# First two score units of each row tile turned by crossbar DMA, GpSimd's sums traded for a subtraction

## The chip, the cores and the metric

One core of a Trainium2 chip runs the whole kernel. The metric is the device time of the program in microseconds, taken over several runs; one further execution was profiled, and its rows are read below.

## What is computed

A graph-attention layer with a residual and a layer norm, for 4096 rows of 128 features (f32) and an adjacency of 4096 x 4096 int32 whose entries are 0 or 1:

```python
hw = hidden[None, :, :] * W[:, None, :]
e = jnp.einsum('knd,md->knm', hw, hidden) + b[:, None, None]
e = jax.nn.leaky_relu(e, negative_slope=0.2)
alpha = jnp.where(adj == 1, e[0], neg)          # heads 1 to 3 answer to adj == 2, 3, 4
alpha = jax.nn.softmax(alpha, axis=-1)
x = _layernorm(x + alpha @ hidden, axis=-1)
```

So for each tile of 128 rows: scores against all 4096 rows, a mask, a leaky relu, a softmax over 4096 columns, a product with the 4096 x 128 features, the residual, and the norm.

## The kernel before, in words

The 4096 rows are 32 tiles of 128. The 4096 columns of a tile are worked in 8 **units** of 512 (g = 0 to 7) for TensorE, and in 4 **quarters** of 1024 (c = 0 to 3) for the other engines. Every engine has its own program, written out by hand as a loop over pairs of tiles (`pair(j)`) with 16 steps r; eight steps, here called **slots** s0 to s7, are one tile. In a slot an engine runs each of its `do_...` functions in the order of its `pair`, and each function finds, from a fixed lag, which tile and which unit or quarter it has in this slot. Nothing is planned at run time: an engine does its list in order and stops at the semaphore waits. "Tile i" is the tile whose scores TensorE makes in these eight slots.

What the lags give, for the engines that matter here:

- TensorE (lines 421 to 534), per slot: scores of one unit of tile i (three f16 matmuls of 512 columns into `score_ps`, L438, L439, L447; a quarter's first unit waits until VectorE has read the quarter two before it), the transposes of one unit of `probs` (four 128 x 128 f32 blocks through the identity into `trans_ps`, L489), and the mix of one unit (four blocks, `probT_hi` against [low | high | ones] parts of x, L516, and `probT_lo` against the high part and the ones, L518, summed in one PSUM bank). Transposes run 13 slots behind the scores, the mix 15 slots behind.
- ScalarE (lines 615 to 704): `do_high` rounds a transposed unit to f16 with the scale 4096 (L675, every slot), `do_relu` makes the kink part of the leaky relu of a quarter (L646, s1, s3, s5, s7), `do_exp` the exponential in place (L664, s0, s2, s4, s6), `do_norm` the output (L687, s7).
- VectorE (lines 780 to 982): `do_low` subtracts the rounded part from a transposed unit (L788, every slot, one slot behind its transposes), `do_masked` adds the mask to a quarter of scores and keeps the row maximum (L835: c = 0, 1, 2 of tile i in s2, s4, s6, c = 3 of the tile before in s0), `do_last_leaky` adds the kink part to quarter 3 (L848, s3), `do_max` and `do_tail` are one-column work, the residual and the statistics (L862 to L869, L881 to L904; the residual in s7).
- GpSimd (lines 321 to 377), in order for tile i: `leaky` of quarter 0 (L336), the mask of quarter 0 of the next tile (L330), `leaky` 1, the deviation (L341, L344), mask 1, `leaky` 2, mask 2, the kept maximum (L353), mask 3.
- SyncE (lines 268 to 294): one load of 2 MB of adjacency per tile, two tiles ahead, and one store of a finished tile. The set-up also has `do_x_low` on VectorE (L752), a subtraction with both operands in SBUF, of which two fall into the first tiles.

The pair of lines that sets the order around the change:

```python
part = probs[:, off % 2, N - HALF:N]
nc.vector.tensor_tensor(part, part, relu[:, 1, :], ALU.add).then_inc(last_leaky_ready, 1)
```

Of the kernel before, what the change touches and what calls it, by code (L numbers as in the profile page):

```python
# [23 lines left out]

# [4 lines left out]
P = 128  # L29
# [10 lines left out]
TINY_SUM = 1e-30  # L40
FLAG_SCORE = 1e15
FLAG_PART = 32768.0
UNITS = 8


def graph_attention(nc, x_d, adj_d, w_d, b_d, out_d):
# [7 lines left out]
    HALF = 2 * BANK  # L54
    QUARTERS = N // HALF
# [8 lines left out]
    with ctx:  # L64
# [20 lines left out]
        probT_lo = sb("probT_lo", [P, 4, BANK], f16)  # L85
        ident = sb("ident", [P, P], f32)
# [55 lines left out]
        adj_begun = [sem(f"adj_begun{s}") for s in range(2)]  # L142
# [3 lines left out]
        adj_loaded = [sem(f"adj_loaded{s}") for s in range(2)]  # L146
# [5 lines left out]
        last_leaky_ready = sem("last_leaky_ready")  # L152
# [4 lines left out]
        probs_ready = sem("probs_ready")  # L157
        transposed = sem("transposed")
# [62 lines left out]

        def over_pairs(eng, pair, peeled, drained=2):
# [27 lines left out]
        LAST_LEAKY_LAG = 11  # L250
# [4 lines left out]
        OFFSET_LAG = MIX_LAG + 16  # L255
# [12 lines left out]
        def _(sp):  # L268
            n = TILES // QUARTERS
            for c in range(QUARTERS):  # L270
                sp.dma_start(x[:, n * c:n * c + n, :], x_rows[:, n * c:n * c + n, :]).then_inc(x_loaded[c], 16)
                if c == 1:
                    sp.dma_start(adj[:, 0, 0:N // 2], adj_tiles[:, 0, 0:N // 2]).then_inc(adj_begun[0], 16)
            sp.dma_start(adj[:, 0, N // 2:N], adj_tiles[:, 0, N // 2:N]).then_inc(adj_loaded[0], 16)
            sp.dma_start(adj[:, 1, 0:N // 2], adj_tiles[:, 1, 0:N // 2]).then_inc(adj_begun[1], 16)
            sp.dma_start(adj[:, 1, N // 2:N], adj_tiles[:, 1, N // 2:N]).then_inc(adj_loaded[1], 16)
# [3 lines left out]
            def pair(j):  # L280
                for s in range(2):
                    i = 2 * j + s
                    if exists(i) and not first(i, 2):
                        sp.wait_ge(mask_ready, QUARTERS * i - QUARTERS)
                        sp.dma_start(adj[:, s, :], adj_tiles[:, bass.ds(i, 1), :]).then_inc(adj_loaded[s], 16)
# [4 lines left out]
            def store(k, s):  # L290
                sp.wait_ge(norm_ready, k + 1)
                sp.dma_start(out_tiles[:, bass.ds(k, 1), :], normed[:, s, :]).then_inc(stored[s], 16)

            over_pairs(sp, pair, peeled=3, drained=3)
# [15 lines left out]
        def _(pool):  # L310
# [10 lines left out]
            def make_mask(i, s, c):  # L321
                cols = slice(HALF * c, HALF * c + HALF)
                if first(i, 2) and c < 2:
                    pool.wait_ge(adj_begun[s], 16)
                elif c == 0 or first(i, 2):
                    pool.wait_ge(adj_loaded[s], 8 * (i - s) + 16)
# [6 lines left out]
            def leaky(i, s, c):  # L333
                part = probs[:, s, HALF * c:HALF * c + HALF]
                pool.wait_ge(relu_ready, QUARTERS * i + c + 1)
                nc.gpsimd.tensor_tensor(part, part, relu[:, c % 2, :], ALU.add).then_inc(leaky_ready, 1)  # L336

# [65 lines left out]
        def _(pe):  # L403
# [71 lines left out]
            def transposes(j, r):  # L475
                off, g = back_t(j, r, T_LAG)
                i = 2 * j + off
                if not exists(i):
                    return
                if first(i) and g in (0, 2):  # L480
                    pe.wait_ge(xT_split, 3 + g // 2)
                    pe.wait_ge(xwT_split, 3 + g // 2)
                if g % 2 == 0:
                    pe.wait_ge(probs_ready, QUARTERS * i + g // 2 + 1)
                if g >= 3 or not first(i):
                    pe.wait_ge(low_ready, UNITS * i + g - (2 if g >= 3 else 4 if g == 2 else 1))
                for k in range(BLOCKS):
                    m = g * BANK + k * P
                    last = nc.tensor.transpose(trans_ps[:, g % 3, P * k:P * k + P], probs[:, off % 2, m:m + P],  # L489
# [3 lines left out]
            def mix(j, r):  # L493
                off, g = back_t(j, r, MIX_LAG)
                i = 2 * j + off
                if not exists(i) or g == 0:
                    return
                if g == 1:
# [566 lines left out]
```

## Time and profile before

| what | value |
|---|---|
| time, median of 3 runs | 500.37 us (499.34 to 500.56) |
| the profiled execution's own time | 499.57 us |
| its span, first to last instruction | 497.7 us |
| granted TensorE clock, mean | 0.996 of full speed |
| busy: TensorE, ScalarE, VectorE, GpSimd | 94%, 89%, 84%, 77% of the span |

The span leaves out 1.87 us around the program. A row of the timeline has the start, the duration, the engine, the line of the kernel, the operation with its operands, and in brackets the idle time before it with what ended it. A recorded duration reaches a little past the start of the next instruction of its engine, so what one instruction costs in a row of them is the distance from start to start.

### The profile page before, as it was taken

How to read it: one execution, taken by the hardware profiler on the slowest of the kernel's cores; microseconds unless marked ns; L12 is line 12 of the kernel's file. 1: busy time of each engine (PE TensorE's matmuls, PEld its weight loads, DVE VectorE, ACT ScalarE, POOL GpSimd, SP SyncE). 2: the span in 40 equal slices, each digit the busy share in tenths (PEclk: the TensorE clock that was granted, in tenths of full speed). 3: DMA queues.
4: the chain of work that ended last, by engine and by line, in shares of the span. 5: the costliest groups of instructions: out<-in, count | busy, mean ns of one | idle time of the engine just before them, and what ended most of it. 6: DMA issues, size and time to landing. Idle time of an engine off the chain costs nothing.

```text
span 497.7 us, 12917 instructions
## 1 busy us (share of the span) xinstructions
PE 467.0 (94%) x3891; PEld 358.0 (72%) x3891; DVE 419.0 (84%) x859; ACT 440.9 (89%) x559; POOL 382.6 (77%) x327
## 2 busy tenths in 40 slices
PE   5968899999999999999999999999999999999973
PEld 4435667777777777777777777777777777777763
DVE  3988878898888889989888898888888988888883
ACT  4777889999999999999999999999999999999982
POOL 1656878888789888888888888879888888898710
PEclk9999999999999999999999999999999999999998
DMA  7962334443334444433344444333444433330000
GB/s 229 365 250 63 127 157 171 175 173 107 117 134 170 174 169 174 157 121 101 147 174 174 169 174 154 103 124 146 174 174 169 174 134 120 120 153 5 6 7 16
DMA packets 14353, 71.52 MB, mean 144 GB/s; under 512 B 1792, under 2 KB 9984, under 8 KB 9984
## 3 DMA queue, kind: packets, MB, share of 16 engines
q1 hardware_dynamic: 13664, 71.31, 39.5%
q8 instruction: 8, 0.13, 0.1%
q10 hardware_dynamic: 672, 0.00, 0.1%
q14 instruction: 9, 0.07, 0.0%
HBM read 69.21 MB, written 2.10 MB: 143 GB/s over the span
## 4 chain that ended last, share of the span: by engine, by line
issue 47%; POOL 33%; PE 9%; DVE 3%; ACT 3%; POOLq 2%; DMA 2%; DVEq 0%; SPq 0%; ACTq 0%
POOL mask L330 18%; POOL probs L336 12%; PE work_ps L516 2%; PE work_ps L489 2%; DMA x<-in_x 2%; POOL var_eps L341 1%; PE work_ps L518 1%; DVE probs L835 1%; PE work_ps L411 1%; POOL row_max L353 1%; ACT probT_hi L675 1%; ACT probs L664 1%; ACT relu L646 1%; POOL rstd L344 1%; DVE probT_lo L788 1%
## 5 line engine op out<-in xcount | busy, mean ns | idle before, releaser
L336 POOL TENSOR_TENSOR probs<-probs,relu 128x1024 f32<-128x1024 f32 x93 | 220.3, 2369 | 68.2 <-ACT relu L646 66.2
L516 PE MATMUL work_ps<-xparts,probT_hi 128*128 128x257 f16 x1024 | 196.0, 274 | 5.8 <-DVE probT_lo L788 3.1
L788 DVE SCALAR_TENSOR_TENSOR probT_lo<-work_ps,probT_hi 128x512 f16<-128x512 f32 x256 | 175.1, 684 | 24.9 <-ACT probT_hi L675 19.5
L518 PE MATMUL work_ps<-xparts,probT_lo 128*128 128x129 f16 x1024 | 184.0, 218 | 0.0
L675 ACT ACTIVATE probT_hi<-work_ps 128x512 f16<-128x512 f32 x256 | 151.9, 593 | 27.1 <-PE work_ps L489 15.7
L489 PEld LDWEIGHTS work_ps<-ident,probs 128*128 128x128 f32 x1024 | 126.5, 140 | 54.1 <-issue 4.4
L489 PE MATMUL work_ps<-ident,probs 128*128 128x128 f32 x1024 | 153.6, 273 | 5.5 <-ACT probs L664 5.0
L330 POOL TENSOR_SCALAR mask<-adj 128x1024 bf16<-128x1024 int32 x128 | 135.9, 1063 | 17.7 <-DMA adj<-in_adj 15.3
L664 ACT ACTIVATE probs<-probs,shift 128x1024 f32<-128x1024 f32 x128 | 146.2, 1142 | 1.9 <-DVE shift L816 1.7
L646 ACT ACTIVATE relu<-probs,relu_bias 128x1024 f32<-128x1024 f32 x124 | 141.7, 1143 | 2.2 <-DVE chunk_max L835 1.5
L835 DVE CUSTOM_DVE_ANT_0 probs<-score_ps,mask,chunk_max 128x1024 f32<-128x1024 f32 x93 | 118.4, 1273 | 0.0
L516 PEld LDWEIGHTS work_ps<-xparts,probT_hi 128*128 128x128 f16 x1024 | 98.9, 97 | 19.3 <-DVE y L892 3.5
L518 PEld LDWEIGHTS work_ps<-xparts,probT_lo 128*128 128x128 f16 x1024 | 100.5, 98 | 2.6
L438 PE MATMUL score_ps<-xT_hi,xwT_hi 128*128 128x512 f16 x248 | 94.0, 379 | 5.2 <-DVE chunk_max L835 4.0
L447 PE MATMUL score_ps<-xT_hi,xwT_lo 128*128 128x512 f16 x248 | 94.0, 379 | 0.0
L439 PE MATMUL score_ps<-xT_lo,xwT_hi 128*128 128x512 f16 x248 | 93.9, 379 | 0.0
L447 PEld LDWEIGHTS score_ps<-xT_hi,xwT_lo 128*128 (+1 forms) x248 | 24.2, 98 | 29.4
L848 DVE TENSOR_TENSOR probs<-probs,relu 128x1024 f32<-128x1024 f32 x31 | 37.7, 1215 | 0.0
L835 DVE CUSTOM_DVE_ANT_0 probs<-score_ps,mask 128x1024 f32<-128x1024 f32 x31 | 37.6, 1214 | 0.0
L904 DVE TENSOR_SCALAR offset<-mean_var,rstd 128x1 f32<-128x1 f32 x32 | 6.8, 213 | 33.5 <-POOL rstd L344 33.5
L438 PEld LDWEIGHTS score_ps<-xT_hi,xwT_hi 128*128 (+1 forms) x248 | 23.8, 96 | 13.3 <-DVE chunk_max L835 7.4
L687 ACT ACTIVATE normed<-y,offset,rstd 128x128 f32<-128x128 f32 x32 | 15.8, 493 | 11.1 <-DVE offset L904 10.9
(66 smaller groups left out, 205.8 us busy)
## 6 DMA issues: line engine op xcount, KB each, us to landing
adj<-in_adj SPq DMA_DIRECT2D x30, 2048.0 KB, 7.7
adj<-in_adj SPq DMA_DIRECT2D x4, 1024.0 KB, 10.5
x<-in_x SPq DMA_DIRECT2D x4, 512.0 KB, 10.5
out<-normed SPq DMA_DIRECT2D x32, 64.0 KB, 1.5
w_col<-in_L_gnn_W ACTq DMA_DIRECT2D x1, 2.0 KB, 4.7
b_all<-in_L_gnn_b ACTq DMA_DIRECT2D x1, 2.0 KB, 7.2
```

What stands on the lines that cost most here:

```text
L330: nc.gpsimd.tensor_scalar(mask[:, s, cols], adj[:, s, cols], -1.0, BIG, ALU.add, ALU.mult).then_inc(mask_ready, 1)
L336: nc.gpsimd.tensor_tensor(part, part, relu[:, c % 2, :], ALU.add).then_inc(leaky_ready, 1)
L438: nc.tensor.matmul(out, xwT_hi[:, rows], xT_hi[:, cols], start=True, stop=False)
L447: nc.tensor.matmul(out, xwT_lo[:, rows], xT_hi[:, cols], start=False, stop=True)\
L489: last = nc.tensor.transpose(trans_ps[:, g % 3, P * k:P * k + P], probs[:, off % 2, m:m + P], ident[:, :])
L516: nc.tensor.matmul(mixed_ps[:, 0:2 * D + 1], hi, xparts[:, m, 0:2 * D + 1], start=(m == 0), stop=False, skip_group_check=True)
L518: last = nc.tensor.matmul(mixed_ps[:, D:2 * D + 1], lo, xparts[:, m, D:2 * D + 1], start=False, stop=(m == TILES - 1), skip_group_check=True)
L646: nc.scalar.activation(relu[:, c % 2, :], probs[:, off % 2, HALF * c:HALF * c + HALF], ACT.Relu, bias=relu_bias[:, :], scale=KINK).then_in ...
L664: nc.scalar.activation(part, part, ACT.Exp, bias=shift[:, s:s + 1], scale=1.0 / SCORE_SCALE).then_inc(probs_ready, 1)
L675: nc.scalar.activation(probT_hi[:, g % 4, :], trans_ps[:, g % 3, :], ACT.Copy, scale=PROB_SCALE).then_inc(high_ready, 1)
L788: nc.vector.scalar_tensor_tensor(out=probT_lo[:, g % 4, :], in0=trans_ps[:, g % 3, :], scalar=PROB_SCALE, in1=probT_hi[:, g % 4, :], op0=A ...
L835: nc.vector.tensor_tensor_reduce(out=probs[:, s, HALF * c:HALF * c + HALF], in0=score_ps[:, c % 2, :], in1=mask[:, s, HALF * c:HALF * c + ...
```

## The change

Of each tile's eight units, the first two (columns 0 to 1023) are no longer transposed by TensorE. ScalarE rounds the quarter to f16 before it is turned (`turn_high`), GpSimd subtracts that from the f32 quarter (`turn_low`), and SyncE issues one crossbar DMA transpose for each of the two parts. TensorE mixes these two units last instead of first. The factor 4096 moves from the rounding of each unit into the shift of the exponential. GpSimd makes two of the four leaky sums instead of three, VectorE two (quarters 2 and 3, in s1 and s3) instead of one. The adjacency of a tile is loaded as four quarters. The residual and the offset move two slots later (s1) and one slot later (s0).

```diff
+TURNED = 2
+UNITS_T = UNITS - TURNED
+    EARLY = 2
-        LAST_LEAKY_LAG = 11
+        LATE_LEAKY_LAG = 9
-        OFFSET_LAG = MIX_LAG + 16
+        TURN_HIGH_LAG = EXP_LAG + 1
+        TURN_MIX_LAG = MIX_LAG + UNITS
+        Y_LAG = TURN_MIX_LAG + TURNED
+        OFFSET_LAG = 32
...
@@ sync
+            def turn_high(i, s):
+                if not first(i, 2):
+                    sp.wait_ge(mixed, UNITS * i - UNITS)
+                    settled(sp)
+                sp.wait_ge(turn_high_ready, i + 1)
+                settled(sp)
+                sp.dma_start_transpose(turned_hi[:, s, :, :], turn_hi[:, s, :]).then_inc(high_turned[s], 16)
...
-                        sp.wait_ge(mask_ready, QUARTERS * i - QUARTERS)
-                        sp.dma_start(adj[:, s, :], adj_tiles[:, bass.ds(i, 1), :]).then_inc(adj_loaded[s], 16)
+                    for c in range(QUARTERS):
+                        if exists(i + 2):
+                            sp.wait_ge(mask_ready, QUARTERS * i + c + 1)
+                            settled(sp)
+                            load_adj(i + 2, s, c)
+                        if c == 2 and exists(i - 1):
+                            turn_high(i - 1, 1 - s)
+                    if exists(i - 1):
+                        turn_low(i - 1, 1 - s)
...
@@ gpsimd
+            def turn_low(i, s):
+                pool.wait_ge(turn_high_ready, i + 1)
+                if not first(i, 2):
+                    pool.wait_ge(low_turned[s], 8 * (i - s))
+                settled(pool)
+                nc.gpsimd.tensor_tensor(turn_lo[:, s, :], probs[:, s, 0:HALF], turn_hi[:, s, :],
+                                        ALU.subtract).then_inc(turn_low_ready, 1)
...
                     for c in range(QUARTERS):
+                        if c == 0 and exists(i - 1):
+                            turn_low(i - 1, 1 - s)
                         if exists(i) and not first(i, HEAD):
-                            if c < QUARTERS - 1:
+                            if c < EARLY:
                                 leaky(i, s, c)
-                            else:
+                            elif c == QUARTERS - 1:
                                 keep_max(i, s)
...
@@ tensor, transposes
-                if not exists(i):
-                    return
...
+                if not exists(i) or g < TURNED:
+                    return
+                t = g - TURNED
...
@@ tensor, mix
+                if exists(i) and g > TURNED:
+                    if g == TURNED + 1:
...
+                        if not first(i):
+                            pe.wait_ge(y_ready, i)
+                        mix_unit(i, TURNED)
+                    mix_unit(i, g)
+                off, g = back(r, TURN_MIX_LAG)
+                i = 2 * j + off
+                if exists(i) and g < TURNED:
+                    mix_turned(i, off % 2, g)
...
+            def mix_turned(i, s, g):
+                if g == 0:
+                    pe.wait_ge(high_turned[s], 8 * (i - s) + 16)
+                    pe.wait_ge(low_turned[s], 8 * (i - s) + 16)
...
@@ scalar
-                nc.scalar.activation(probT_hi[:, g % 4, :], trans_ps[:, g % 3, :], ACT.Copy,
-                                     scale=PROB_SCALE).then_inc(high_ready, 1)
+                nc.scalar.activation(probT_hi[:, t % 4, :], trans_ps[:, t % 3, :],
+                                     ACT.Copy).then_inc(high_ready, 1)
+            def do_turn_high(j, r):
+                off, u = back(r, TURN_HIGH_LAG)
...
+                act.wait_ge(probs_ready, QUARTERS * i + 1)
...
+                nc.scalar.activation(turn_hi[:, s, :], probs[:, s, 0:HALF],
+                                     ACT.Copy).then_inc(turn_high_ready, 1)
...
                     do_head_relu(j, r)
+                    do_turn_high(j, r)
                     do_high(j, r)
@@ vector
-                nc.vector.scalar_tensor_tensor(out=probT_lo[:, g % 4, :], in0=trans_ps[:, g % 3, :], scalar=PROB_SCALE,
-                                               in1=probT_hi[:, g % 4, :], op0=ALU.mult, op1=ALU.subtract)\
-                    .then_inc(low_ready, 1)
+                nc.vector.tensor_tensor(probT_lo[:, t % 4, :], trans_ps[:, t % 3, :], probT_hi[:, t % 4, :],
+                                        ALU.subtract).then_inc(low_ready, 1)
...
-                                        None, ALU.mult).then_inc(shift_ready, 1)
+                                        LOG_SCALE, ALU.mult, ALU.add).then_inc(shift_ready, 1)
...
+            def do_late_leaky(j, r):
+                off, u = back(r, LATE_LEAKY_LAG)
+                i = 2 * j + off
+                if u not in (0, 2) or first(i, HEAD) or not exists(i):
+                    return
+                c = EARLY + u // 2
+                dve.wait_ge(relu_ready, QUARTERS * i + c + 1)
+                part = probs[:, off % 2, HALF * c:HALF * c + HALF]
+                nc.vector.tensor_tensor(part, part, relu[:, c % 2, :], ALU.add).then_inc(late_leaky_ready, 1)
```

In slots, the new order on the engines is: TensorE s0 scores, transposes, second turned unit's mix; s1 scores, transposes; s2 scores, transposes, two mixes; s3 and s4 scores, transposes, mix; s5 and s6 scores, mix; s7 scores, transposes (the first of the next tile), first turned unit's mix. VectorE s0 low, offset, masked 3, maxima; s1 reciprocal, low, residual, shift, late sum of quarter 2; s2 low, statistics, masked 0; s3 low, late sum of quarter 3; s4 low, masked 1; s5 low; s6 masked 2; s7 nothing. ScalarE s0 high, exp 3, norm; s1 high, relu 3; s2 high, exp 0; s3 `turn_high`, high, relu 0; s4 high, exp 1; s5 relu 1; s6 exp 2; s7 high, relu 2.

## Rows read from the trace of the kernel before

**Rows 1.** The page: the span, and part 1, busy time and share by engine.

```profile
span 497.7 us, 12917 instructions
...
PE 467.0 (94%) x3891; PEld 358.0 (72%) x3891; DVE 419.0 (84%) x859; ACT 440.9 (89%) x559; POOL 382.6 (77%) x327
```

**Rows 2.** Windows of a tile each: length, busy PE, PEld, DVE, ACT, POOL, clock, DMA.

```profile
250.00:264.10 14.10, 14.10 (x124) 11.03 (x122) 12.43 (x28) 13.29 (x18) 12.18 (x11) 1.00 0.42 152
264.10:278.50 14.40, 14.16 (x121) 10.91 (x120) 12.33 (x27) 13.40 (x18) 11.91 (x11) 1.00 0.44 156
```

**Rows 3.** Timeline, VectorE: quarter 0 of tile 2 and of tile 31 masked.

```profile
46.42 1.21 DVE L835 CUSTOM_DVE_ANT_0 probs<-score_ps,mask 128x1024 f32<-128x1024 f32 x1
...
460.19 1.21 DVE L835 CUSTOM_DVE_ANT_0 probs<-score_ps,mask 128x1024 f32<-128x1024 f32 x1
```

**Rows 4.** Timeline, all engines: one slot's scores, transposes, mix, rounding, low part.

```profile
250.21 0.38 PE L438 MATMUL score_ps<-xT_hi,xwT_hi 128*128 128x512 f16 x1
...
250.86 0.60 PE L489 MATMUL work_ps<-ident,probs 128*128 128x128 f32 x4
...
251.29 0.27 PE L516 MATMUL work_ps<-xparts,probT_hi 128*128 128x257 f16 x1
...
251.57 0.60 ACT L675 ACTIVATE probT_hi<-work_ps 128x512 f16<-128x512 f32 x1 [0.20 <-PE work_ps L489]
...
251.97 0.38 PE L438 MATMUL score_ps<-xT_hi,xwT_hi 128*128 128x512 f16 x1
...
252.29 0.69 DVE L788 SCALAR_TENSOR_TENSOR probT_lo<-work_ps,probT_hi 128x512 f16<-128x512 f32 x1 [0.45 <-ACT probT_hi L675]
```

**Rows 5.** Timeline, VectorE, slots s3 to s5 of a tile.

```profile
261.67 0.69 DVE L788 SCALAR_TENSOR_TENSOR probT_lo<-work_ps,probT_hi 128x512 f16<-128x512 f32 x1
262.27 1.22 DVE L848 TENSOR_TENSOR probs<-probs,relu 128x1024 f32<-128x1024 f32 x1
263.40 0.68 DVE L788 SCALAR_TENSOR_TENSOR probT_lo<-work_ps,probT_hi 128x512 f16<-128x512 f32 x1
264.00 1.27 DVE L835 CUSTOM_DVE_ANT_0 probs<-score_ps,mask,chunk_max 128x1024 f32<-128x1024 f32 x1
...
265.20 0.69 DVE L788 SCALAR_TENSOR_TENSOR probT_lo<-work_ps,probT_hi 128x512 f16<-128x512 f32 x1
```

**Rows 6.** Timeline, ScalarE: norm, rounding, exponential, rounding.

```profile
256.97 0.49 ACT L687 ACTIVATE normed<-y,offset,rstd 128x128 f32<-128x128 f32 x1 [0.26 <-DVE offset L904]
257.37 0.58 ACT L675 ACTIVATE probT_hi<-work_ps 128x512 f16<-128x512 f32 x1
257.85 1.14 ACT L664 ACTIVATE probs<-probs,shift 128x1024 f32<-128x1024 f32 x1
258.89 0.58 ACT L675 ACTIVATE probT_hi<-work_ps 128x512 f16<-128x512 f32 x1
```

**Rows 7.** Timeline, ScalarE: a quarter rounded from SBUF to f16 in the set-up.

```profile
34.58 1.04 ACT L602 ACTIVATE xparts<-x 128x1024 f16<-128x1024 f32 x1
```

**Rows 8.** Timeline, GpSimd around VectorE's sum at 262.27.

```profile
261.17 1.05 POOL L330 TENSOR_SCALAR mask<-adj 128x1024 bf16<-128x1024 int32 x1
263.75 2.37 POOL L336 TENSOR_TENSOR probs<-probs,relu 128x1024 f32<-128x1024 f32 x1 [1.54 <-ACT relu L646]
```

**Rows 9.** DMA queues (packets, MB, share of 16 engines) and issues (KB, us to landing).

```profile
q10 hardware_dynamic: 672, 0.00, 0.1%
...
adj<-in_adj SPq DMA_DIRECT2D x30, 2048.0 KB, 7.7
```

**Rows 10.** Timeline, VectorE and GpSimd, set-up: both-in-SBUF subtraction, alone and beside GpSimd.

```profile
11.60 1.23 DVE L752 SCALAR_TENSOR_TENSOR xparts<-x,xparts 128x1024 f16<-128x1024 f32 x1 [0.98 <-ACT xparts L602]
...
34.76 2.36 POOL L336 TENSOR_TENSOR probs<-probs,relu 128x1024 f32<-128x1024 f32 x1 [0.60 <-ACT relu L646]
...
35.65 2.55 DVE L752 SCALAR_TENSOR_TENSOR xparts<-x,xparts 128x1024 f16<-128x1024 f32 x1
...
37.09 2.01 POOL L330 TENSOR_SCALAR mask<-adj 128x1024 bf16<-128x1024 int32 x1
```

More of the change, by code:

```diff
@@ L157, in graph_attention @@
         probs_ready = sem("probs_ready")
+        turn_high_ready = sem("turn_high_ready")
+        turn_low_ready = sem("turn_low_ready")
+        high_turned = [sem(f"high_turned{s}") for s in range(2)]
+        low_turned = [sem(f"low_turned{s}") for s in range(2)]
         transposed = sem("transposed")
@@ L220, in first, with wait_low, wait_mixed @@
             return isinstance(tile, int) and tile < n
+        def wait_low(eng, i, t):
+            if t >= 3 or not first(i):
+                eng.wait_ge(low_ready, UNITS_T * i + t - 2)
+        def wait_mixed(eng, i, t):
+            if t >= 4:
+                eng.wait_ge(mixed, UNITS * i + t - 3)
+            elif not first(i):
+                eng.wait_ge(mixed, UNITS * i - UNITS + (t + 5 if t < 2 else t + 1))
         def over_pairs(eng, pair, peeled, drained=2):
@@ L282, in pair @@
                     i = 2 * j + s
-                    if exists(i) and not first(i, 2):
-                        sp.wait_ge(mask_ready, QUARTERS * i - QUARTERS)
-                        sp.dma_start(adj[:, s, :], adj_tiles[:, bass.ds(i, 1), :]).then_inc(adj_loaded[s], 16)
+                    for c in range(QUARTERS):
+                        if exists(i + 2):
+                            sp.wait_ge(mask_ready, QUARTERS * i + c + 1)
+                            settled(sp)
+                            load_adj(i + 2, s, c)
[3 more added lines that the diff above has]
+                        turn_low(i - 1, 1 - s)
                     k = i - STORE_LAG
@@ L291, in store @@
                 sp.wait_ge(norm_ready, k + 1)
+                settled(sp)
                 sp.dma_start(out_tiles[:, bass.ds(k, 1), :], normed[:, s, :]).then_inc(stored[s], 16)
-            over_pairs(sp, pair, peeled=3, drained=3)
+            for j in range(3):
+                pair(j)
+            with sp.Fori(3, PAIRS - 1) as j:
+                pair(j)
+            for j in range(PAIRS - 1, PAIRS + 3):
+                pair(j)
             for s in range(2):
@@ L322, in make_mask @@
                 cols = slice(HALF * c, HALF * c + HALF)
[L323 to L326, printed above, removed]
+                pool.wait_ge(adj_loaded[s][c], 8 * (i - s) + 16)
                 if not first(i, 2):
@@ L505, in mix_unit @@
             def mix_unit(i, g):
+                t = g - TURNED
                 if first(i):
                     pe.wait_ge(xparts_ready, g // 2 + 1)
-                    if g == 0:
+                    if t == 0:
                         pe.wait_ge(ones_ready, 1)
-                pe.wait_ge(low_ready, UNITS * i + g + 1)
+                pe.wait_ge(low_ready, UNITS_T * i + t + 1)
+                for k in range(BLOCKS):
+                    last = mix_block(g * BLOCKS + k, probT_hi[:, t % 4, P * k:P * k + P],
+                                     probT_lo[:, t % 4, P * k:P * k + P], t == 0 and k == 0, False)
@@ L518, in mix_unit @@
[L518 to L519 removed]
+                    last = mix_block(m, turned_hi[:, s, m, :], turned_lo[:, s, m, :],
+                                     False, g == TURNED - 1 and k == BLOCKS - 1)
                 last.then_inc(mixed, 1)
```

115 lines of the change are left out of this document (61 added, 54 removed).

## The prediction, made before the changed kernel ran

> **What bounds the kernel now.** The page comes first [rows 1]: four engines are busy 77 to 94% of the span, so the share alone does not name the bound. The windows of one tile each do [rows 2]: TensorE is busy for 14.10 of 14.10 us in one tile and 14.16 of 14.40 in the next, at full clock, while ScalarE has 13.3, VectorE 12.4 and GpSimd 12.1. The period of a tile is the distance between the same instruction of tile 2 and of tile 31, (460.19 - 46.42)/29 = 14.27 us [rows 3]. One slot of TensorE, from start to start of the first instruction of each kind [rows 4], is 0.65 for the scores, 0.43 for the transposes and 0.68 for the mix, 1.76 together; eight of these are 14.08. So in steady state the kernel runs at TensorE's own sum, and about 0.2 us a tile is waiting.
>
> **The change, part by part.** Prices are start to start.
>
> TensorE loses two transposed units: 8 x 1.76 - 2 x 0.43 = 13.22 a tile. If that were all, 29 tiles would give back 1.05 us each.
>
> VectorE loses two low parts of 0.60 and gains a sum of 1.13 [rows 5]: 12.38, the mean of its two windows, becomes 12.31. The low part keeps its operand from PSUM and its size, so it keeps 0.60. The constants added to one-column operations ride in instructions that run anyway.
>
> ScalarE loses two roundings of 0.48 [rows 6] and gains one of 1024 columns from SBUF, recorded with 1.04 for the same shape [rows 7]: no change.
>
> GpSimd loses a sum of 2.37 and gains the subtraction `turn_low`, which the trace has not: f32 and f16 in, f16 out. The lower bound is the one-operand mask of the same columns with its 1.05, the upper bound the two-operand sum with its 2.37 [rows 8]; the sum is the nearest row (same engine, columns and operand count), and 2.37 is the value I use.
>
> The DMA side. A tile's adjacency takes 7.7 us to land [rows 9]. A turned part is 256 KB, an eighth of that: 0.96 us at the same rate is the lower bound. Above, q10's 672 packets took 0.1% of 16 engines' 497.7 us, 12 ns each; if each f16 element went by itself, 131072 packets over 16 engines would be 98 us. I take the low end, the nearer row in size and in queue. There is cover: `turn_low` is done about 10 us into a tile's slots, and its turned units are mixed first in s7 of the next tile, some 20 us later. SyncE has no other work to speak of; behind the wait for `turn_high` stand the last quarter's load, the second transpose and the store, and the load is for a mask two tiles on. Cost nothing, as long as the two transposes and the adjacency fit a period: (14.27 - 7.7)/2 = 3.3 us each. The Trainium skill (Advanced Engine Details and Errata, X-Bar Transpose (TRN2)) says that transposing DMAs run as fast as plain ones; by that the sum is the same as by the low end, and no row here shows one.
>
> The order. Here the gain of TensorE goes. Before, VectorE's list was spread over the slots like TensorE's. After, s0 to s4 hold both late sums, the residual and three masked quarters, and s7 holds nothing. Follow one tile from the start of the low part in s0, called time 0. VectorE goes through to the low part of s5 without a pause: 12.31 less that low part (0.60) and the masked quarter of s6 (1.20 [rows 5]) is 10.51. The low part ends at 11.20, TensorE takes it over at 11.32 (0.12, as ScalarE's end at 252.17 to 252.29 [rows 4]), mixes it (0.68), makes the scores of s7 (0.65) and the transposes (0.43), and 1.00 after the last of these comes the next low part of s0, through ScalarE (251.29 to 252.29 [rows 4]). That is 14.08: a loop through three engines that VectorE's order closes, and TensorE's 13.22 hides inside it. By this alone the kernel gains 14.27 - 14.08 = 0.19 a tile, 5.5 us.
>
> The collision. The rows show that VectorE and GpSimd do not run freely together: the subtraction with both operands in SBUF takes 1.23 while GpSimd is idle, and 2.55 when it is issued during a GpSimd sum [rows 10]; counted back from its end it began at 36.97, 2.21 after the start of that sum. The mask behind it takes 2.01 for 1.05. So both engines wait, in turn; GpSimd's three instructions lost 0.96. A masked quarter, with one operand from PSUM, is not touched (264.00 beside GpSimd's sum at 263.75 [rows 5, 8]). VectorE's sum of today also has both operands in SBUF, and it runs from 262.27, when GpSimd has just ended its mask and waits for ScalarE until 263.75 [rows 5, 8]. The change puts `turn_low` into this very gap.
>
> When does each come? ScalarE, from time 0: TensorE's mix, scores and transposes (-1.00 + 0.68 + 0.65 + 0.43), 0.28 to the rounding of s0 [rows 4], so 1.04; then rounding 0.48, exp 1.04, norm 0.40, rounding 0.48, relu (priced as exp) 1.04, rounding 0.48 [rows 6], exp 0 to its end 1.14 and a handover of 0.1, `turn_high` 1.04, a handover of 0.1: `turn_low` can start at 7.34. GpSimd is free by then, since its 12.05 [rows 2] and two losses of 0.96 leave 2 us of a period of 16. VectorE reaches the late sum of quarter 3 at 10.51 - 1.20 - 0.60 - 1.13 = 7.58, or later if the sum of quarter 2 has met a mask (up to 0.9). So `turn_low` is first, by 0.24 at least, and the sum starts at 7.34 + 2.21 = 9.55, 1.97 late. Everything behind it in the loop moves along, and so does the period: 14.08 + 1.97 = 16.05. ScalarE and TensorE only gain slack, so nothing hides it; what the first collision costs is swallowed by the second. The Trainium skill (SBUF — State Buffer, Who interferes with whom) says that whichever of two such instructions comes first keeps the shared ports for its whole length; by that 2.37 would stand for 2.21, and the period would be 16.2 (556 us). The row decides here.
>
> **The sum.** 29 x (16.05 - 14.27) = +51.6 on the profiled execution's 499.57 (span 497.7 and 1.87 around it): 551. The median of the runs is 500.37, 0.8 above that execution, within what I round. Head and drain hold the same instructions but for the turned ones; I take nothing for them.
>
> **The rivals.** First, the late sum wins the race: the margin is 0.24 us, built from a dozen prices. If `turn_low` is released over 0.24 late, or VectorE comes that much early, then VectorE's sum of quarter 3 goes through, GpSimd waits for 1 us instead, and the period is 14.08 plus what the sum of quarter 2 waits, 0 to 0.2: 494 to 500, so faster or no change. For it: GpSimd then needs 12.05 + 1.92 = 13.97 of 14.08, has no idle time, and so would come late to `turn_low` again; this state holds itself. Against it: the sum of quarter 2, at about 3.8, falls among the masks, and any wait there gives the race to `turn_low`. Chance 0.30, of which 0.20 faster and 0.10 within the 0.3% that a measurement of this kernel can tell from no change.
>
> Second, part of the price: `turn_low` at its lower bound would release the ports 1.3 us sooner, a period of 14.74 and 513 us; tiles that take turns between both outcomes give (14.08 + 16.05)/2 = 15.07 and 523. Chance 0.13, between 503 and 538.
>
> Third, the transposes become the bound. At 32 B a packet, 8192 packets x 12 ns / 16 = 6.1 us each, so 7.7 + 12.3 = 20 us a tile, 666 us; any price above (16.05 - 7.7)/2 = 4.2 shows. Against it: the cover of 20 us takes all latency, only throughput counts. Chance 0.05.
>
> Fourth, TensorE's 13.22 is reached because ScalarE or VectorE turn out shorter than priced: 29 x 1.05 = 30 us less, 469. VectorE's list speaks against it, as its loop is 14.08 without any collision. Chance 0.02.
>
> **The numbers.** The forecast has 0.50, by itself 538 to 562 (a period of 15.6 to 16.4). For 8 in 10 the range takes in the second rival and most of the first: 491 to 562; the transposes as a bound and TensorE's full gain are left out. Faster 0.20 + 0.02; no change 0.10; slower 0.50 + 0.13 + 0.05.
>
> **What would show it.** Right: VectorE's late sums have two durations in the lines by form, about 1.2 to 2.1 for quarter 2 and over 3 for quarter 3, each of the latter ending about 1.1 after a `turn_low` on the timeline; masked quarter 0 comes every 16 us; TensorE is busy about 13.2 of 16 us, and waits for the low part and for the masked quarter in s4 to s6; GpSimd's idle time is ahead of `turn_low`, put down to ScalarE. Wrong: a late sum of 1.2 in s3 with `turn_low` stretched past 3 (the race), TensorE waiting for the turned units' DMAs (the third rival), VectorE without idle time ahead of the low part in s0 (the loop), or `turn_low` far from 2.37.

## The result, and the profile after

The changed kernel takes 555.64 us (median of 4 runs, 554.84 to 556.31) against 500.03 for the kernel before on the same chip: a ratio of 1.111, 95% interval 1.109 to 1.114. It is slower by 11%.

The page of the changed kernel, answering to [rows 1, 9]: the span, part 1, the queue of the loads and transposes (packets, MB, share of 16 engines), and two DMA issues with the median us to landing.

```profile
span 553.3 us, 12839 instructions
...
PE 462.2 (84%) x3635; PEld 323.6 (58%) x3635; DVE 447.8 (81%) x826; ACT 439.3 (79%) x527; POOL 405.2 (73%) x328
...
q1 hardware_dynamic: 94784, 88.10, 61.9%
...
turned_hi<-turn_hi SPq DMA_TRANSPOSE x32, 2.7
turned_lo<-turn_lo SPq DMA_TRANSPOSE x32, 5.0
```

No engine is above 84% now. The busiest engine of before has lost work, and the time has gone up: the engines wait for each other, and the timeline shows in which circle. The first and last row answer to [rows 3]; those between are one tile on VectorE (DVE), GpSimd (POOL) and ScalarE (ACT).

```profile
46.00 1.21 DVE L934 CUSTOM_DVE_ANT_0 probs<-score_ps,mask 128x1024 f32<-128x1024 f32 x1
...
249.65 0.69 DVE L885 TENSOR_TENSOR probT_lo<-work_ps,probT_hi 128x512 f16<-128x512 f32 x1 [1.68 <-ACT probT_hi L758]
...
250.92 0.21 DVE L1004 TENSOR_SCALAR offset<-mean_var,rstd 128x1 f32<-128x1 f32 x1 [0.57 <-POOL rstd L413]
...
254.37 0.20 DVE L969 TENSOR_SCALAR shift<-max_kink,max_part 128x1 f32<-128x1 f32 x1
...
254.50 1.21 DVE L948 TENSOR_TENSOR probs<-probs,relu 128x1024 f32<-128x1024 f32 x1
...
254.61 1.15 ACT L747 ACTIVATE probs<-probs,shift 128x1024 f32<-128x1024 f32 x1
...
255.93 1.06 ACT L771 ACTIVATE turn_hi<-probs 128x1024 f16<-128x1024 f32 x1 [0.17 <-ACT probs L747]
...
257.20 2.14 POOL L404 TENSOR_TENSOR turn_lo<-probs,turn_hi 128x1024 f16<-128x1024 f32 x1 [3.02 <-ACT turn_hi L771]
...
258.25 2.16 DVE L948 TENSOR_TENSOR probs<-probs,relu 128x1024 f32<-128x1024 f32 x1
...
259.30 3.33 POOL L397 TENSOR_TENSOR probs<-probs,relu 128x1024 f32<-128x1024 f32 x1
...
260.34 0.68 DVE L885 TENSOR_TENSOR probT_lo<-work_ps,probT_hi 128x512 f16<-128x512 f32 x1
...
263.61 2.35 POOL L397 TENSOR_TENSOR probs<-probs,relu 128x1024 f32<-128x1024 f32 x1
...
266.35 0.57 POOL L413 TENSOR_TENSOR rstd<-var_eps,minus_half 128x1 f32<-128x1 f32 x1
...
266.95 0.21 DVE L1004 TENSOR_SCALAR offset<-mean_var,rstd 128x1 f32<-128x1 f32 x1 [0.57 <-POOL rstd L413]
...
513.14 1.21 DVE L934 CUSTOM_DVE_ANT_0 probs<-score_ps,mask 128x1024 f32<-128x1024 f32 x1
```

The reader is to see three things.

**The period.** (513.14 - 46.00)/29 = 16.11 us, against 14.27 before; two longer tiles at the start are in this mean, and the steady tiles take 16.05. 29 x 1.84 = 53.4; the span behind the last of these rows is 40.2 us against 37.5, +2.7, and the first comes 0.4 earlier: 55.7 us, the whole difference.

**The meeting.** The late sum of quarter 3 is issued at 258.25, 1.05 after `turn_low`, and ends at 260.41. The late sum of quarter 2, which meets nothing, takes 1.21, so that of quarter 3 lost 0.95; GpSimd's next sum takes 3.33 for its usual 2.35 and lost 0.98. The order is the forecast one, the size on VectorE half of the 1.97.

**A wait that was not forecast.** `offset` in s0 waits for GpSimd's reciprocal root, in every tile. Followed from one `offset` to the next, start to start: to `shift` 3.45, through the exponential of quarter 0 and `turn_hi` to `turn_low` 2.83, to GpSimd's first sum 2.10, and through that sum, a mask, the second sum and the root to the next `offset` 7.65. Together 16.03: a second loop, through GpSimd, as long as a steady tile. This is the one without slack. In the forecast's loop the low part of s0 is done 0.6 us before `offset` may start.

This wait was there to be read before the change. The view of line L904 in the kernel before (the instruction, then who ended its engine's idle time: us, times):

```profile
L904 DVE TENSOR_SCALAR offset<-mean_var,rstd x32: 205/214/215, 71.2 to 492.6; 128x1 f32<-128x1 f32 x32
...
  POOL rstd L344: 33.5, 30
```

33.5 us in 30 tiles, 1.1 a tile, on an engine that was busy 84%. So the experiments had to separate three candidates: the meeting of `turn_low` and the late sum in VectorE's loop, the loop through the reciprocal root, and the transposes.

### The profile page after: what moved, and what is told of

It reads as the page before. It is cut to its first block and busy times, and to the rows that moved or that the text cites. A ratio compares the mean times of both kernels' runs of the same rounds, so it can differ in the third digit from the quotient of the medians.

```text
span 553.3 us, 12839 instructions
## 1 busy us (share of the span) xinstructions
PE 462.2 (84%) x3635; PEld 323.6 (58%) x3635; DVE 447.8 (81%) x826; ACT 439.3 (79%) x527; POOL 405.2 (73%) x328
## 3 DMA queue, kind: packets, MB, share of 16 engines
q1 hardware_dynamic: 94784, 88.10, 61.9%
## 5 line engine op out<-in xcount | busy, mean ns | idle before, releaser
L581 PE MATMUL work_ps<-xparts,probT_hi 128*128 128x257 f16 x768 | 148.7, 278 | 43.8 <-DVE probT_lo L885 24.4
L885 DVE TENSOR_TENSOR probT_lo<-work_ps,probT_hi 128x512 f16<-128x512 f32 x192 | 131.4, 685 | 56.0 <-ACT probT_hi L758 55.1
L397 POOL TENSOR_TENSOR probs<-probs,relu 128x1024 f32<-128x1024 f32 x62 | 175.5, 2830 | 0.8 <-ACT relu L729 0.8
L758 ACT ACTIVATE probT_hi<-work_ps 128x512 f16<-128x512 f32 x192 | 113.8, 594 | 41.7 <-PE work_ps L560 38.2
L391 POOL TENSOR_SCALAR mask<-adj 128x1024 bf16<-128x1024 int32 x128 | 133.1, 1048 | 17.0 <-DMA adj<-in_adj 14.1
L404 POOL TENSOR_TENSOR turn_lo<-probs,turn_hi 128x1024 f16<-128x1024 f32 x32 | 68.4, 2137 | 102.4 <-ACT turn_hi L771 102.4
L583 PE MATMUL work_ps<-xparts,probT_lo 128*128 128x129 f16 x768 | 139.3, 220 | 0.0
L560 PE MATMUL work_ps<-ident,probs 128*128 128x128 f32 x768 | 116.5, 275 | 5.2 <-ACT probs L747 5.2
L948 DVE TENSOR_TENSOR probs<-probs,relu 128x1024 f32<-128x1024 f32 x62 | 106.6, 1720 | 0.0
L581 PE MATMUL work_ps<-xparts,turned_hi 128*128 128x257 f16 x256 | 49.7, 274 | 0.0
L583 PE MATMUL work_ps<-xparts,turned_lo 128*128 128x129 f16 x256 | 46.4, 218 | 0.0
```

The source lines that it names most:

```text
L391: nc.gpsimd.tensor_scalar(mask[:, s, cols], adj[:, s, cols], -1.0, BIG, ALU.add, ALU.mult).then_inc(mask_ready, 1)
L560: last = nc.tensor.transpose(trans_ps[:, t % 3, P * k:P * k + P], probs[:, off % 2, m:m + P], ident[:, :])
L581: nc.tensor.matmul(mixed_ps[:, 0:2 * D + 1], hi, xparts[:, m, 0:2 * D + 1], start=begin, stop=False, skip_group_check=True)
L583: return nc.tensor.matmul(mixed_ps[:, D:2 * D + 1], lo, xparts[:, m, D:2 * D + 1], start=False, stop=end, skip_group_check=True)
L758: nc.scalar.activation(probT_hi[:, t % 4, :], trans_ps[:, t % 3, :], ACT.Copy).then_inc(high_ready, 1)
L885: nc.vector.tensor_tensor(probT_lo[:, t % 4, :], trans_ps[:, t % 3, :], probT_hi[:, t % 4, :], ALU.subtract).then_inc(low_ready, 1)
```

## The experiments

Times are medians; "period" is worked out as above, from masked quarter 0 of tiles 2 and 31. All ratios are to the kernel before on the same chip (499.9 to 500.5).

**1. Offset and norm two slots later**, in s2: the wait for the root goes, everything else stays.

```diff
-        OFFSET_LAG = 32
+        OFFSET_LAG = 34
```

> The offset of VectorE and the norm of ScalarE two slots later (s2), nothing else. Theory (the meeting of the late sum of quarter 3 with turn_low sets the period): the 0.6 to 0.9 us that VectorE now waits in s0 for the reciprocal root only turn into a longer wait at the late sum, which grows from 2.2 towards 3.0; period 15.9 to 16.1, time 549 to 556. Rival (the order of VectorE's list, with its wait in s0, sets the period, and the meeting is a bystander): 0.9 us less per tile, about 529.

Measured 544.26 us, ratio 1.088 (1.086 to 1.091), period 15.71: a little under the theory's range, and far from the rival's number. The timeline of two neighbouring tiles, the late sum of quarter 3 (L948) and `turn_low` (L404):

```profile
299.03 1.19 DVE L948 TENSOR_TENSOR probs<-probs,relu 128x1024 f32<-128x1024 f32 x1
...
299.12 3.09 POOL L404 TENSOR_TENSOR turn_lo<-probs,turn_hi 128x1024 f16<-128x1024 f32 x1 [3.83 <-ACT turn_hi L771]
...
313.64 2.14 POOL L404 TENSOR_TENSOR turn_lo<-probs,turn_hi 128x1024 f16<-128x1024 f32 x1 [0.57 <-ACT turn_hi L771]
...
313.71 3.15 DVE L948 TENSOR_TENSOR probs<-probs,relu 128x1024 f32<-128x1024 f32 x1
```

Without the wait for the root, VectorE comes 1 us earlier, and the race is open: whoever is first by 0.09 or 0.07 us goes through, and the other waits. Where `turn_low` is first, the sum takes 3.15, the full 1.96 more that the forecast had; where the sum is first, `turn_low` takes 3.09. The tiles take turns. In the same two tiles the sum of quarter 2 meets a GpSimd mask:

```profile
294.51 1.86 DVE L948 TENSOR_TENSOR probs<-probs,relu 128x1024 f32<-128x1024 f32 x1
...
309.22 1.82 DVE L948 TENSOR_TENSOR probs<-probs,relu 128x1024 f32<-128x1024 f32 x1
```

It loses about 0.62 in nearly every tile. The forecast's loop accounts for the rest of the loss: 14.08 + 0.62 = 14.70 in one tile and, with the 1.96, 16.66 in the next, and from one masked quarter 0 to the next the steady tiles take 14.68 and 16.66 in turn. (Three, the second one shown among them, take a microsecond more; TensorE's granted clock was 0.72 of full speed between 318 and 324 us there.)

**2. Both late sums together** in s2, behind masked quarter 0, away from `turn_low`.

```diff
-        LATE_LEAKY_LAG = 9
+        LATE_LEAKY_LAG = 10
...
-                if u not in (0, 2) or first(i, HEAD) or not exists(i):
+                if u or first(i, HEAD) or not exists(i):
                     return
-                c = EARLY + u // 2
+                for c in range(EARLY, QUARTERS):
```

> Both late sums in s2 behind masked quarter 0, where GpSimd is idle; same work. Theory: no late sum meets turn_low for long, both durations near 1.2 to 1.7, and the period falls until VectorE's wait for the reciprocal root in s0 closes the loop: about 14.9, time about 521. Rival (the loop alone, no matter what meets): 550 or more.

Measured 583.20 us, ratio 1.165 (1.163 to 1.167), period 16.97: slower still, and the expectation missed. The timeline, the two sums as one row (x2) beside `turn_low`:

```profile
315.51 4.29 DVE L948 TENSOR_TENSOR probs<-probs,relu 128x1024 f32<-128x1024 f32 x2
...
316.42 2.29 POOL L404 TENSOR_TENSOR turn_lo<-probs,turn_hi 128x1024 f16<-128x1024 f32 x1 [3.13 <-ACT turn_hi L771]
...
333.27 2.36 DVE L948 TENSOR_TENSOR probs<-probs,relu 128x1024 f32<-128x1024 f32 x2
```

In about two tiles of three (the mean of all 62 sums is 1.81) `turn_low` comes while the first sum runs and gets in ahead of the second: 4.29 for 2.36. TensorE waits longer, and its mean granted clock is 0.937 of full speed against 0.987 in the changed kernel; how much of the loss is the clock was not separated.

**3. Both edits together.**

> Late sums together in s2, and offset and norm in s2. Theory: neither wait is left, the period is the loop of 14.1 to 14.3, time 497 to 504, about the kernel before. Rival (TensorE's sum of 13.2 becomes the bound once nothing meets): about 472. Rival (GpSimd and its meetings set the period whatever the order): 520 or more.

Measured 501.46 us, ratio 1.003 (1.001 to 1.005), period 14.27, as expected. The timeline of one period, low part of s0 (L885), the sums, `turn_low`:

```profile
311.97 0.69 DVE L885 TENSOR_TENSOR probT_lo<-work_ps,probT_hi 128x512 f16<-128x512 f32 x1 [1.81 <-ACT probT_hi L758]
...
317.73 2.36 DVE L948 TENSOR_TENSOR probs<-probs,relu 128x1024 f32<-128x1024 f32 x2
...
319.44 2.64 POOL L404 TENSOR_TENSOR turn_lo<-probs,turn_hi 128x1024 f16<-128x1024 f32 x1 [1.67 <-ACT turn_hi L771]
...
326.16 0.69 DVE L885 TENSOR_TENSOR probT_lo<-work_ps,probT_hi 128x512 f16<-128x512 f32 x1 [1.80 <-ACT probT_hi L758]
```

`turn_low` is issued while the second sum runs, so it is GpSimd that waits (2.64 for 2.14); nothing waits for the root, and a steady tile takes 14.19. With every part of the change in place and only the order mended, all 54 us are gone, and nothing is gained: TensorE's 13.22 stays hidden, and VectorE still waits 1.80 for ScalarE ahead of the low part of s0.

**4. `turn_low` on one of its 1024 columns.** The low part of the turned units is left out but for that column; every instruction, wait and transpose stays.

```diff
-                nc.gpsimd.tensor_tensor(turn_lo[:, s, :], probs[:, s, 0:HALF], turn_hi[:, s, :],
+                nc.gpsimd.tensor_tensor(turn_lo[:, s, 0:1], probs[:, s, 0:1], turn_hi[:, s, 0:1],
```

> turn_low on one column only, so the low part of the turned units is left out but for that column; waits and order stay. Theory: the late sum of quarter 3 takes 1.2, the wait for the reciprocal root in s0 goes too, since GpSimd is 3 us earlier, and the period is the loop of 14.1, time about 497. Rival (the meeting is only a part, the new order of VectorE costs the rest): 525 to 540.

Measured 524.02 us, ratio 1.047 (1.046 to 1.049), period 15.14: the rival's side. The late sums are free (1.20 and 1.21), and yet 24 us remain. The timeline from one masked quarter 0 (L937) over GpSimd's first sum (L400) and `offset` (L1007) to the next:

```profile
304.40 1.21 DVE L937 CUSTOM_DVE_ANT_0 probs<-score_ps,mask 128x1024 f32<-128x1024 f32 x1
...
306.96 2.67 POOL L400 TENSOR_TENSOR probs<-probs,relu 128x1024 f32<-128x1024 f32 x1 [1.60 <-ACT relu L732]
...
313.96 0.21 DVE L1007 TENSOR_SCALAR offset<-mean_var,rstd 128x1 f32<-128x1 f32 x1 [0.57 <-POOL rstd L416]
...
319.49 1.21 DVE L937 CUSTOM_DVE_ANT_0 probs<-score_ps,mask 128x1024 f32<-128x1024 f32 x1
```

GpSimd's first sum now waits for ScalarE's relu, which waits for masked quarter 0: 2.56 + 7.00 + 5.53 = 15.09. This is the loop through the root again, closed at another place. Its last piece, `offset` to masked quarter 0, holds the late sum of quarter 2.

**5. No DMA transposes.** TensorE mixes the rounded and low parts as they lie, unturned, so the mix of the first 1024 columns is another one.

```diff
-                        if c == 2 and exists(i - 1):
-                            turn_high(i - 1, 1 - s)
-                    if exists(i - 1):
-                        turn_low(i - 1, 1 - s)
...
-                    last = mix_block(m, turned_hi[:, s, m, :], turned_lo[:, s, m, :],
+                    last = mix_block(m, turn_hi[:, s, P * m:P * m + P], turn_lo[:, s, P * m:P * m + P],
```

> The changed kernel without its 64 DMA transposes: TensorE mixes the rounded and the low parts as they lie, unturned (so the mixed values of the first 1024 columns are others than the reference's); every engine's instructions stay. Theory (the transposes cost nothing, the hold-ups on VectorE set the period): 552 to 558 us, no change from the changed kernel. Rival (the transposes take DMA time or SyncE's queue that something waits for): 545 us or less, down to 30 us less if adjacency came late because of them.

Measured 557.95 us, ratio 1.117 (1.113 to 1.121): nothing is given back without them. They cost no time.

**6. Three sums on GpSimd, one on VectorE**, as before the change, with the turning.

```diff
-    EARLY = 2
+    EARLY = 3
...
-                if u not in (0, 2) or first(i, HEAD) or not exists(i):
+                if u != 2 or first(i, HEAD) or not exists(i):
                     return
-                c = EARLY + u // 2
+                c = QUARTERS - 1
```

> The changed kernel with three leaky sums on GpSimd and only the last one on VectorE, as before the change; the turning stays. GpSimd then has 12.05 (its window before) + 2.14 (turn_low) = 14.19 of its own, and the last sum on VectorE takes the ports from it for 1.1 to 1.2: 15.3 to 15.6 a tile. Theory (GpSimd plus VectorE's sum share the ports): 528 to 542 us. Rival (the sum given to VectorE was the harm; without it TensorE or the loop of 14.08 decides): 494 to 505.

Measured 550.06 us, ratio 1.101 (1.097 to 1.105), period 15.94: 8 us above the expected range. The timeline, VectorE's one late sum, `turn_low`, `offset`:

```profile
311.61 0.21 DVE L1007 TENSOR_SCALAR offset<-mean_var,rstd 128x1 f32<-128x1 f32 x1 [2.16 <-POOL rstd L413]
...
317.69 1.19 DVE L951 TENSOR_TENSOR probs<-probs,relu 128x1024 f32<-128x1024 f32 x1
...
317.86 3.02 POOL L404 TENSOR_TENSOR turn_lo<-probs,turn_hi 128x1024 f16<-128x1024 f32 x1 [0.70 <-ACT turn_hi L774]
...
327.53 0.21 DVE L1007 TENSOR_SCALAR offset<-mean_var,rstd 128x1 f32<-128x1 f32 x1 [2.15 <-POOL rstd L413]
```

Here the late sum wins every race and VectorE is never blocked by `turn_low`, and the kernel is hardly faster than the changed one: `offset` waits 2.15 for the root. It is the loop of the changed kernel again: `turn_low` starts 6.25 behind one `offset`, and the next `offset` 9.67 behind `turn_low`, together 15.92. The forecast had counted GpSimd's work, not the loop that it closes.

**7. The two sums alone**: the kernel before, nothing turned, with VectorE making quarters 2 and 3.

```diff
+    EARLY = 2
...
-        LAST_LEAKY_LAG = 11
+        LAST_LEAKY_LAG = 9
...
-                if u or first(i, HEAD) or not exists(i):
+                if u not in (0, 2) or first(i, HEAD) or not exists(i):
```

> The kernel before with the leaky sums of quarters 2 and 3 on VectorE and nothing turned: the other part of the change alone. GpSimd has 12.05 - 2.37 = 9.7 of a tile, VectorE 12.38 + 1.13 = 13.5. Theory (the loss needs GpSimd's turn_low in the gap that VectorE's sum of quarter 3 used): 497 to 510. Rival (two sums on VectorE are enough for the loss): 525 or more.

Measured 523.01 us, ratio 1.046 (1.043 to 1.050), period 15.07: above the theory, just under the rival. The timeline, the same three instructions as in experiment 4:

```profile
302.19 1.21 DVE L833 CUSTOM_DVE_ANT_0 probs<-score_ps,mask 128x1024 f32<-128x1024 f32 x1
...
304.75 2.61 POOL L337 TENSOR_TENSOR probs<-probs,relu 128x1024 f32<-128x1024 f32 x1 [4.16 <-ACT relu L644]
...
311.71 0.21 DVE L903 TENSOR_SCALAR offset<-mean_var,rstd 128x1 f32<-128x1 f32 x1 [1.05 <-POOL rstd L345]
...
317.49 1.21 DVE L833 CUSTOM_DVE_ANT_0 probs<-score_ps,mask 128x1024 f32<-128x1024 f32 x1
```

2.56 + 6.96 + 5.78 = 15.30 in this tile. The same loop as in experiment 4, with the same 523 to 524 us, reached from the other side: moving the sum of quarter 2 to VectorE, ahead of masked quarter 0, costs 23 us by itself, with no turning at all.

**8 to 10. The reciprocal root earlier.** GpSimd makes the root (two instructions on one column) ahead of its second sum instead of behind it, 3.4 us earlier, when its input has long been there. The same edit in three kernels: in that of experiment 7, in the kernel before, and in that of experiment 4.

```diff
-                        if c == 1 and exists(i - 3):
+                        if c == 0 and exists(i - 3):
                             deviation(i - 3, 1 - s)
```

> The two sums on VectorE alone (523 us), and GpSimd makes the reciprocal root ahead of its second leaky sum instead of behind it, 3.4 us earlier. Theory (the loss of the two sums goes through the loop from masked quarter 0 over ScalarE's relu, GpSimd's sums and the reciprocal root to VectorE's offset, into which the sum of quarter 2 was put): 496 to 504. Rival (VectorE's own list of 13.5 with its meetings with GpSimd is the loss): 515 to 525, no change.

> The kernel before with that same step alone, the reciprocal root 3.4 us earlier. There VectorE waits 31.3 us in 28 tiles for it. Theory (that loop of 14.47 in one tile and about 14.0 in the next sets the 14.27; without it TensorE's 14.08 remains): 493 to 497. Rival (TensorE sets the period in any case and the wait is slack): 498.5 to 501.

> The changed kernel with turn_low cut to one of its 1024 columns (the low part of the turned units is then left out but for that column; 524 us) and the reciprocal root 3.4 us earlier. Theory (what was left there is the loop through the reciprocal root alone, and with both hold-ups gone VectorE's loop of 14.08 remains): 494 to 502. Rival (the turning or VectorE's list costs something by itself): 510 or more.

The two sums alone fall from 523.01 to 501.05 us (ratio 1.001, interval 1.000 to 1.002), back to the time of the kernel before: what set their 523 was the loop through the root. The kernel before falls to 492.33 (ratio 0.984, 0.981 to 0.986), a little under the expected 493: what its 14.27 had above TensorE's sum was that loop. A window of 14 us of it, and the same window of the two sums alone with the earlier root (length, busy PE, PEld, DVE, ACT, POOL, clock, DMA):

```profile
300.00:314.00 14.00, 14.00 (x122) 10.96 (x121) 12.68 (x27) 13.27 (x18) 11.89 (x11) 1.00 0.43 154
...
300.00:314.00 14.00, 13.91 (x119) 10.58 (x118) 13.83 (x28) 13.09 (x18) 9.59 (x10) 1.00 0.43 154
```

In the first, TensorE is busy without a gap. In the second, VectorE is nearly full: with the root early in both kernels, the two sums still cost 501.05 - 492.33 = 8.7 us, so the rival, VectorE's own list with its meetings, is not ruled out for that part. The kernel with `turn_low` on one column falls from 524.02 to 506.93 (1.013, 1.011 to 1.014), 5 us short of the theory's range. Its period is 14.55; VectorE's late sum of quarter 2 starts ahead of a GpSimd mask's end there and takes longer:

```profile
304.71 1.78 DVE L951 TENSOR_TENSOR probs<-probs,relu 128x1024 f32<-128x1024 f32 x1
```

It loses 0.57, and the period stands 0.47 above 14.08: as in experiment 1, the small meeting that the forecast called swallowed is paid.

**11. The loop opened.** Experiment 3's kernel, with the transposes and the rounding of the first transposed unit in s6 instead of s7 and its low part in s7 instead of s0 (from the third tile on).

```diff
+        def back_first(j, r, lag):
+            off, g = back_t(j, r, lag - 1)
+            if g == TURNED and exists(2 * j + off) and not first(2 * j + off, 2):
+                return off, g
...
-                off, g = back_t(j, r, T_LAG)
+                off, g = back_first(j, r, T_LAG)
...
-                off, g = back_t(j, r, HI_LAG)
+                off, g = back_first(j, r, HI_LAG)
...
-                off, g = back_t(j, r, LO_LAG)
+                off, g = back_first(j, r, LO_LAG)
```

> The kernel with both remedies (both late sums in s2 behind masked quarter 0, offset and norm in s2), and beside them the transposes and the rounding of the first transposed unit moved from s7 to s6 and its low part from s0 to s7, where VectorE idles. The loop then loses the transposes (0.43), ScalarE (1.00) and the low part (0.60): 12.05. Theory A (the loop of 14.08 is all that hid TensorE's gain): a period of 13.2 to 13.5, 470 to 480 us. Theory B (GpSimd and VectorE's two sums take turns, 11.75 + 2.36 = 14.1, so that sum bounds next): 495 to 502, no change from the kernel with both remedies.

Measured 491.13 us, ratio 0.983 (0.979 to 0.986), period 13.99: between the two. It beats both kernels, but not the kernel before with the earlier root alone (492.33, ratio 0.984, experiment 9): against that one nothing clear of the noise is gained. The period fits theory B's 14.1, and GpSimd has no idle time left; experiment 12 and its rows show another loop of that length.

**12. Less on GpSimd**: the same, with the addition of epsilon and the copy of the row maximum on VectorE.

```diff
-                nc.gpsimd.tensor_scalar(var_eps[:, s:s + 1], mean_var[:, s, 1:2], EPS, None,
-                                        ALU.add).then_inc(eps_added, 1)
...
+                    nc.vector.tensor_scalar(var_eps[:, s:s + 1], mean_var[:, s, 1:2], EPS, None,
+                                            ALU.add).then_inc(eps_added, 1)
```

> The kernel with the loop opened (491 us, a period of 13.99 in which GpSimd never idles), with the addition of epsilon (0.30 start to start) and the copy of the row maximum (0.15) moved from GpSimd to VectorE. Theory (GpSimd with the time that VectorE's two sums take from it is the bound there): a period of 13.5 to 13.7, TensorE's 13.22 close behind: 476 to 484 us. Rival (VectorE, with its 12.3 and what it waits, is the bound): 491 or more.

Measured 498.95 us, ratio 0.996 (0.995 to 0.997), period 14.20: slower than without, though GpSimd idles again (2.55 ahead of `turn_low`). The timeline of experiment 11's kernel shows why, with TensorE's mix in s2 (L589) and VectorE's reciprocal of the sum in s1 (L989), which waits for the last mix:

```profile
314.28 0.28 PE L589 MATMUL work_ps<-xparts,probT_hi 128*128 128x257 f16 x1 [0.64 <-DVE probT_lo L893]
...
321.31 0.17 DVE L989 RECIPROCAL inv_sum<-work_ps 128x1 f32<-128x1 f32 x1 [0.43 <-PE work_ps L591]
...
328.27 0.28 PE L589 MATMUL work_ps<-xparts,probT_hi 128*128 128x257 f16 x1 [0.64 <-DVE probT_lo L893]
```

7.03 us of gapless mixes, scores and transposes on TensorE, then 6.96 on VectorE (residual, masked quarter 0, both late sums, low part) until the mix: 13.99, a loop of two engines without a wait for GpSimd. In experiment 12 the VectorE part is again 6.96 and the TensorE part 7.24: the addition of epsilon stands ahead of masked quarter 1, makes it 0.33 later (3.87 behind the sums' start instead of 3.54), and TensorE's scores in s4 wait 0.20 for it. As the edit made this loop longer, it does not tell what GpSimd alone would have allowed.

## Why the prediction was right or wrong

**The time and the sign** came as forecast: 555.64 for 551, and steady tiles of 16.05 (16.11 in the mean) for 16.05. Of the 4 us between 551 and the profiled execution's 555.15, 1.7 are the mean period and 2.2 the head and the drain, which the forecast put at nothing. The step behind the number was only half right, and that the period fits so well is luck: in VectorE's list the late sum lost 0.95 instead of 1.97, and a pause that the forecast did not have, 0.57 and 0.25, made up for most of the rest.

**Right:** the race at `turn_low`. It came 7.55 after the low part of s0 (forecast 7.34), ahead of the late sum, with 2.14 us (forecast 2.37, between the ends 1.05 and 2.37), and GpSimd idles 3.02 ahead of it, put down to ScalarE. Both engines lose about a microsecond by it, where VectorE was to lose two; the sign that the prediction named, a late sum of quarter 3 of over 3, did not come (2.16). The next low part stands 10.69 after that of s0 (forecast 10.68). That a whole tile's block of 1.96 would follow without the other wait, experiment 1 shows in every second tile.

**Wrong: "VectorE goes through to the low part of s5 without a pause".** It pauses in s0, 0.57 for the reciprocal root, and stands idle for another 0.25 behind `offset`. The loop was built from VectorE, TensorE and ScalarE alone, and GpSimd entered only as the one that holds the ports and has 2 us to spare. It does idle 3.02, but ahead of `turn_low`; from there to the root it has no gap, and the root feeds VectorE's `offset`. Two ways lead from `offset` back to the root. The shorter one goes through the sum of quarter 2, masked quarter 0 and ScalarE's relu to GpSimd's first sum; it set the time in experiments 4 and 7, 23 to 24 us above the kernel before, and the earlier root took that back in experiment 8. The longer one, 16.03, leaves VectorE at `shift`, ahead of that sum, and goes through `turn_hi`, `turn_low` and the meeting at its end; it costs the other 32 (555.6 against 524.0 in experiment 4). Cutting one loop leaves another: 544.3 without the wait for the root, 524.0 without `turn_low`, 501.5 without both hold-ups.

**Half right: "in steady state the kernel runs at TensorE's own sum, and about 0.2 us a tile is waiting".** Masked quarter 0 in the kernel before, three tiles in a row:

```profile
246.48 1.21 DVE L835 CUSTOM_DVE_ANT_0 probs<-score_ps,mask 128x1024 f32<-128x1024 f32 x1
...
260.53 1.22 DVE L835 CUSTOM_DVE_ANT_0 probs<-score_ps,mask 128x1024 f32<-128x1024 f32 x1
...
275.00 1.21 DVE L835 CUSTOM_DVE_ANT_0 probs<-score_ps,mask 128x1024 f32<-128x1024 f32 x1
```

One tile takes 14.05, TensorE's sum; the next takes 14.47, and the 0.4 more is the loop through the root. Making the root earlier was worth 8 us (experiment 9, 492.3). The row of L904 told it.

**Right: the loop of 14.08 hides TensorE's gain.** With both hold-ups gone a steady tile takes 14.19 (experiment 3), and opening the loop brings 10 us (experiment 11). Not right was that the loss of quarter 2's sum is swallowed: 0.62 is paid in experiment 1 and 0.57 in experiment 10. What was not foreseen is that the next loop stands at 13.99, only 0.1 lower than the forecast one.

**Right: the transposes cost nothing** (experiment 5), but not at the price taken. The queue's share falls from 61.9% of 553.3 us to 39.0% of 555.8 without them: 126 us of all 16 engines for 64 transposes, 1.96 each, twice the low end of 0.96, and 1056 packets each. (In the other kernels the same packets take up to 376 us, experiment 3; by the same subtraction that is 2.5 each.) The threshold of 3.3 held. The Trainium skill (Advanced Engine Details and Errata, X-Bar Transpose (TRN2)) has transposing DMAs as fast as plain ones; this trace does not agree: the 39.0% are 217 us for 71.31 MB, 0.80 for 256 KB of plain transfers, so a transpose of that size takes about 2.5 times as much.

**The ports.** The late sum at 258.25 ended at 260.41 and takes 1.21 when it is free, so it began at about 259.20, 2.00 after the start of `turn_low`, whose row is 2.14 and whose successor starts after 2.10. The Trainium skill (SBUF — State Buffer, Who interferes with whom) has the first of the two keep the shared pair for its whole length; the trace agrees to within 0.1 to 0.15 us. The forecast's 2.21 by the row and 2.37 by the rule were both longer than these 2.00, as `turn_low` was priced 0.23 too high.

## What to carry to other kernels

Before a step is moved in a kernel with several engines at 80 to 95%, list every wait of every engine in one steady tile and follow each one round until it meets itself: the period is the longest such circle, and a full engine need not be in it. A one-column instruction (here `offset`, 0.2 us) can close the circle, and where two circles are nearly as long, undoing one part gives back only a part (11 and 32 of 56 us here): take both away, and each from both sides. It paid here to put a consumer of a result that nobody needs soon late, and its producer early: one changed number in GpSimd's list was worth 8 us, without any of the change, and the best kernel with the change (491.1) is not clearly faster than that one (492.3).

## What the runs showed of the hardware

Of two instructions with both operands in SBUF, one on VectorE and one on GpSimd, the one that is issued first went through in experiment 1, by as little as 0.07 us, and the other lost 1.96 on VectorE or 0.95 on GpSimd; which of them was first changed from tile to tile. Of two such sums on VectorE back to back, the second does not follow at once where GpSimd has one waiting (4.29 for 2.36, experiment 2); where GpSimd's is issued during the second sum, it is GpSimd's that loses (2.64 for 2.14, experiment 3). GpSimd's subtraction into f16 with one f16 operand takes 2.14 where the f32 sum of the same columns takes 2.35.
